# Writing out four looped stages of a six-stage kernel item by item

### What is the reference?

```python
def _layer(x, wqkv, qs, ksc, wo, lg, lb, w1, b1, w2, b2):
    h = shift_token(x)                    # second half of the features from the token before
    q, k, v = split(h @ wqkv)             # 8 heads of 64
    q, k = rotary_xpos(l2norm(q) * qs, l2norm(k) * ksc)
    x = x + local_attention(q, k, v) @ wo # windows of 64, each looks at itself and the one before
    h = layernorm(shift_token(x)) * lg + lb
    a, g = split(h @ w1 + b1)             # 341 columns each
    return x + (a * gelu(g)) @ w2 + b2
```

### Which lines change?

The loop is replaced by the steps that it stood for, on every engine, in all four stages.

```diff
@@ -243,12 +243,7 @@
 
             def on(i):
                 return tuple(0 <= i + s < NB for s in (1, 0, -1, -2))
-            for i in range(-1, 2):
-                step(i, i % 2, on(i))
-            with eng.Fori(2, NB - 3, 2) as i:
-                step(i, 0, on(2))
-                step(i + 1, 1, on(2))
-            for i in range(NB - 2, NB + 2):
+            for i in range(-1, NB + 2):
                 step(i, i % 2, on(i))
```

### What did one profiled run look like?

The page is one execution under the profiler, slowest core; times in us unless marked ns, Lnnn a source line. Parts: engine busy times, 40 slices in busy tenths (PEclk is TensorE's granted clock), DMA queues, the critical chain, the costliest instruction groups (busy, mean ns, idle before and its releaser), DMA issues.

```text
span 3027.8 us, 120517 instructions
## 1 busy us (share of the span) xinstructions
PE 2754.2 (91%) x50306; PEld 1963.3 (65%) x50306; DVE 1881.8 (62%) x3667; ACT 1588.1 (52%) x3236; POOL 1267.9 (42%) x944
## 2 busy tenths in 40 slices
PE   3999999998799999998699999997869999999788
PEld 2777777776466666665466666665756666666577
DVE  3677767674355555553577777774647777777565
ACT  1444444443244444343477777773327777777533
POOL 3434344441000000000577777761236777776444
PEclk9899999999699999999899999998989999999999
DMA  1000000000011111110211111111221111111133
GB/s 31 22 20 25 23 22 25 20 23 15 25 31 32 28 30 33 32 31 19 60 38 36 35 35 38 36 33 51 79 80 33 38 35 35 36 38 36 34 106 101
DMA packets 233846, 113.34 MB, mean 37 GB/s; under 512 B 90768, under 2 KB 223952, under 8 KB 233488
## 3 DMA queue, kind: packets, MB, share of 16 engines
q1 hardware_dynamic: 216080, 99.53, 12.6%
q10 hardware_dynamic: 17408, 8.39, 0.9%
HBM read 60.41 MB, written 29.36 MB: 30 GB/s over the span
## 4 chain that ended last, share of the span: by engine, by line
PE 75%; DMA 8%; ACT 7%; issue 3%; SPq 3%; DVE 2%; POOL 1%; DVEq 0%; ACTq 0%; POOLq 0%
PE bank L733 10%; PE t_ps L715 9%; DMA hs<-h_d 7%; PE nat L693 6%; PE nat L954 5%; ACT wpT L1244 4%; PE nat L940 4%; PE t_ps L672 4%; PE t_ps L980 4%; PE nat L968 4%; PE bank L980 4%; PE nat L931 4%; PE bank L793 3%; PE bank L834 2%; PE t_ps L1004 2%
## 5 line engine op out<-in xcount | busy, mean ns | idle before, releaser
L1131 ACT ACTIVATE pT<-t_ps 128x1024 f32<-128x1024 f32 (+3 forms) x512 | 360.2, 703 | 545.3 <-PE t_ps L715 542.1
L1358 DVE TENSOR_REDUCE negmax<-nat 128x8 f32<-128x512 f32 (+3 forms) x256 | 380.3, 1485 | 269.7 <-PE nat L693 269.7
L569 POOL TENSOR_TENSOR rot<-rot 128x512 f32<-128x512 f32 x256 | 323.4, 1274 | 349.8 <-DVE rot L1539 342.8
L715 PE MATMUL t_ps<-qT,kT 32*64 32x256 f32 (+1 forms) x8192 | 383.9, 302 | 4.4 <-issue 4.3
L1238 ACT ACTIVATE wprobs<-nat,wbias,q_rn 128x128 f32<-128x128 f32 x1024 | 371.2, 476 | 4.7 <-DVE wbias L1566 4.7
L504 POOL TENSOR_TENSOR rstd<-vare,neg_half 128x2 f32<-128x2 f32 x64 | 44.6, 697 | 644.6 <-DVE vare L1401 644.6
L693 PE MATMUL nat<-kT,qT 32*64 32x64 f32 (+1 forms) x8192 | 263.1, 312 | 1.0 <-issue 1.0
L1371 DVE RECIPROCAL inv<-bank 128x256 f32<-128x256 f32 x64 | 112.5, 1757 | 243.8 <-PE bank L733 243.8
L715 PEld LDWEIGHTS t_ps<-qT,kT 32*64 32x64 f32 x8192 | 230.9, 135 | 27.1 <-issue 6.8
L1561 DVE TENSOR_REDUCE wnegmax<-nat 128x8 f32<-128x1024 f32 x128 | 155.9, 1218 | 118.2 <-PE nat L931 118.2
L954 PEld LDWEIGHTS nat<-wv,wpT 128*64 128x64 f32 x4096 | 131.6, 139 | 107.9 <-ACT wpT L1244 74.8
(11 more groups left out here) (166 smaller groups left out, 5994.9 us busy)
## 6 DMA issues: line engine op xcount, KB each, us to landing
wv<-wv SPq DMA_DIRECT2D x128, 130.0 KB, 2.3
hx<-h_d SPq DMA_DIRECT2D x96, 128.0 KB, 2.5
x_d<-res SPq DMA_DIRECT2D x64, 128.0 KB, 2.1
h_d<-hy SPq DMA_DIRECT2D x64, 128.0 KB, 1.9
hs<-h_d SPq DMA_DIRECT2D x96, 64.0 KB
xt<-in_x SPq DMA_DIRECT2D x32, 128.0 KB, 2.2
xr<-in_x SPq DMA_DIRECT2D x32, 128.0 KB, 2.3
qT<-negmax_T SPq DMA_DIRECT2D x256, 4.0 KB
```

What stands on the lines that cost most here:

```text
L569: tt(rot[:, t, a], rot[:, t, a], rot2[:, t, a], ALU.add).then_inc(S(f"c_rs{t}{a}"), 1)
L715: last = mm(t_ps[QC * j:QC * j + QC, r % 2, qs * k:qs * k + qs], kT[rows, m, g if layer == 0 else 0, QC * jc:QC * jc + QC], qT[rows, m, g, ...
L1131: nc.scalar.activation(pT[:, m % 2, p0:p0 + 4 * qs].rearrange("p (r s) -> p r s", r=2), t_ps[:, :, 0:2 * qs], ACT.Exp).then_inc(S("e"), 1)
L1358: v.tensor_reduce(negmax[:, :, :, c], nat[:, :, 0:2 * keys].rearrange("p r (k s) -> p r k s", k=2), axis=AX, op=ALU.max, negate=True).then ...
```

### What were the times without the change?

| What | Value |
|---|---|
| median of three runs | 3036.72 us (3035.39 to 3036.87) |
| the profiled execution's own time | 3029.6 us |
| its span | 3027.8 us |
| TensorE busy over the span | 2754.2 us (91%) |
| TensorE busy in 60 us of C0 (1740 to 1800) | 56.86 us |
| TensorE busy in 60 us of D0 (2100 to 2160) | 53.27 us |
| TensorE busy in 60 us of stage B (1200 to 1260) | 59.67 us |
| granted TensorE clock in all three of these | 1.00 |
| DMA queue for instructions (q8), whole span | 303 packets, 4.96 MB |
| the same in 1600 to 2000 (C0) and in 2100 to 2220 (D0) | none |
| chain that ended last, 1700 to 2250: loads of hs | 22.4% |

### Did it help?

Faster: a run takes 1.3% less time than it did.

The kernel with the four stages written out took 2997.66 us (median of 6 runs, 2994.12 to 3004.14) against 3036.8 us for the kernel before, run beside it (6 runs, 3034.47 to 3049.18). The ratio is 0.9868, 95% interval 0.9848 to 0.9887: 1.3% faster, 34 to 46 us.

What follows compares the result with a forecast made beforehand. Local-attention stages were taken as bound by TensorE, gated stages by the sync engine's serial load-and-wait loop. Gains of 17 us each, 34 us in sum, less 3 us for code fetch, gave 3006 us, between 2988 and 3024.

Steps and rivals of the forecast that it cites:

- 17 us for the attention stages: Local-attention stages: looped items at 18.38 us, written out 18.07; 0.31 us x 56 = 17 us, all on the path.
- 17 us for the gated ones: Gated stages: 14 us from the loads plus shorter waits and other issues; at most 31 us possible, 17 taken.
- 3 us for code to fetch: Gated stages: code transfers share the queues with the loads on the chain, so 3 us were taken off.
- The price of a written-out item: Attention stages: the first written-out item after the loop takes 18.07 us, against 18.38 us for looped ones.
- 14 us for the loads: Gated stages, sync engine: first to third load 1.05 us looped, 0.80 written out; 0.25 x 56 = 14 us.
- 3 more, for waits and other issues: Gated stages: the 4.95 us interval also holds waits and issues that shorten, so 17 us taken instead of 14.
- the forecast quarter of a microsecond: Gated stages: first to third load falls from 1.05 to 0.80 us an item, and the next item waits for it.
- strongest counter-argument: Gated stages: fetches delay each landing by some 0.9 us, costing 50 us against 20 gained, 3067 us; slower had chance 0.07.
- That fetching keeps up: Written-out code arrives in time where work is queued: a written-out stage fetched 1.38 MB in 400 us, TensorE 99% busy.

### Why was the prediction right?

The forecast was 3006 us, between 2988 and 3024; measured were 2997.66 us, 39 us less than before where 31 were forecast. The forecast added up 17 us for the attention stages and 17 us for the gated ones, and took off 3 us for code to fetch.

**The main cause.** Every wait and every DMA address of the looped steps cost its engine extra register instructions (two small ones stand before each load of the gated part, and were gone after), and each stage's chain runs through one or two such engines; written out, those instructions are gone. With only the sync engine written out the kernel is 0.45% faster and only the gated stages move; with all the others written out, and not the sync engine, it is 0.85% faster and the attention stages have their whole gain. With the loop kept and its turn lengthened from 2 to 14 steps, so that 14 turns a stage become 2 and the registers stay, the time stays too (ratio 1.0011), though about 9 us of it are stalls at the change of turns that the two-step loop doesn't have. The branch is the small part: an attention item takes 18.31 us within the long turn, 18.37 on the mean of the two-step loop, and 18.06 written out, so 0.25 of 0.31 us are registers and 0.06 the branch and what goes with it, about 0.13 us a turn. In the gated stages of the long turn the stretch from the first to the third load keeps its looped length, 1.05 and 1.03 us against 0.78 written out.

**The attention stages, 17 us forecast, were right.** The price of a written-out item was read from the last written-out step of the kernel before, 18.07 us against 18.38 us in the loop. The changed kernel has 18.06 us, and its two inner parts are 17.3 us shorter. The reading held because a kernel that writes out the ends of its loop holds its own experiment. What it did not tell is whose instructions they were: with VectorE alone written out the item is 18.20 us, since VectorE's addition, which the next scores wait for, starts 0.2 us sooner; with TensorE alone 18.25 us, since its own wait before the product with v is shorter.

**The gated stages, 17 us forecast, came out in sum.** The forecast read 14 us for the loads from the trace (0.25 us an item) and chose 3 more, for waits and other issues, of the 17 that it held possible. The stretch from first to third load lost the forecast quarter of a microsecond (1.03 to 0.78 us), and the instructions between landing and first load gave another 0.15 us, so 0.40 us of the sync engine's own time per item, 22 us over 56. The traces suggest that the landings give part of it back, which the forecast did not have. Take the sync engine's time from one landing to the next third load, 1.26 us looped or 0.86 us written out, off the intervals from item to item: the landing takes 3.49 to 3.69 us in the five traces in which that engine loops two steps a turn (mean 3.58), and 3.70 to 3.74 in the two in which it is written out (mean 3.73). The 3.69 are those of the first trace of the kernel before, so the step of 0.15 us rests on the means of few traces. Net 0.40 - 0.15 = 0.25 us an item, 14 us over 56, near what the sync engine alone measured (13.6 us, 9 to 18). So a gain that the forecast put too low and a loss that it left out nearly cancel, and that the sum of this part came out at 17 us in the inner parts was in part luck. The profile shows the third load's issue taking longer when it follows more closely, 0.95 us on the mean of D0 after against 0.78 and 0.72 in the two traces before; what makes it so was not isolated. The Trainium skill, page DMA: Bandwidth & Descriptors, section Anatomy of one DMA — SWDGE (gpsimd) path, puts most of the fixed 2 us of a transfer that GpSimd issues into the receipt of the last byte. The loads here are issued by the sync engine, and no run separates that part.

**What was mis-sized.** The 3 us taken off for code fetch was for a cost that no trace shows: the changed D0 fetched 9 packets of code (q8 and q14) in 90 us, on queues of their own and not on that of the loads. The forecast's strongest counter-argument was that fetches delay every landing by 0.9 us; the mean landing is 3.7 us against 3.6. That fetching keeps up was read from a stretch of stage A with TensorE called 99% busy; it is 98% there (391.65 of 400 us), which changes nothing. Missing was the shortening outside the inner parts, about 4 us over the four stages in the traces. Some of that is scatter, as the end of C1, from its thirty-first item on, took 57.3 and 60.7 us in two traces of the same kernel, so it could not have been read from the rows. The inner parts gave the 34 us that the two terms add up to before the 3 us are taken off, the whole stages 38 us in the traces, and the measured times 39 us (34 to 46).

**What stays open.** Whether the engines besides the sync engine give anything in the gated part. With all of them written out its load intervals are 4.78 and 4.75 us, against 4.81 and 4.83 in one trace of the kernel before and 4.95 and 4.90 in the other; the scatter covers it. TensorE is now 57.1 of 60 us busy in the gated part (2100 to 2160 us). Before, it was 53.3 in one trace and 56.9 in the other, so that share scatters too. It leaves 2.9 us of idle TensorE for 13 items, by which some 0.2 us an item or 12 us over 56 is the most that is still to be had there, by this estimate.

```profile
2100.00:2160.00 60.00, 56.93 (x341) 46.67 (x340) 40.41 (x141) 20.69 (x51) 17.83 (x25) 1.00 0.32 84
...
2100.00:2160.00 60.00, 57.10 (x341) 46.53 (x340) 40.81 (x144) 21.66 (x54) 18.60 (x26) 1.00 0.33 87
```

The first row is from the second trace of the kernel before, the other from the kernel after. A row gives, after the stretch and its length, the busy us of TensorE's products and weight loads, VectorE, ScalarE and GpSimd, then granted clock, DMA share and GB/s.

### What carries over to other kernels?

The loop with counts and addresses in registers cost here about 0.1 to 0.2 us for each wait or load that stood on the chain (0.40 us for a wait and three loads, 0.17 for VectorE's part, 0.12 for TensorE's), and TensorE, busy for 57 of 60 us, didn't hide it, since the chain passed through another engine's sequencer. Look for the loop's written-out first and last steps in the same trace: their length against that of the looped steps is the gain of writing all out, and lengthening the turn from 2 to 14 steps brought none of it. If code size matters, write out only the engine that the chain runs through: the sync engine's program, a few instructions per item, gave a third of the whole gain.

### What did the runs show that was not expected?

A backward branch was cheap with the short body and dear with the long one. In the two-step loop it costs some 0.13 us a turn, and both instruction queues, q8 and q14, are idle from 1600 to 2000 us. With 14 steps a turn the two items at the one change of turns cost 20.63 + 20.38 - 2 x 18.31 = 4.4 us in C0, with TensorE idle for 2.42 us; the instruction queues moved 11 packets in the 20 us around it (1745 to 1765), and 1 to 4 in each 20 us from 1500 to 1740:

```profile
q14 instruction: 8, 0.07, 1.2%
q8 instruction: 3, 0.05, 1.0%
```

The Trainium skill, page Runtime: NRT & Kernel Launch, section Instruction fetch mechanics, says that a taken branch to a target outside what the engine holds forces a DMA fetch before execution can go on. The stall and the packets agree with that, and so does its absence in the short loop; that the fetch is what holds TensorE is not shown beyond this. The Trainium skill gives this in the same section as one reason why kernels prefer full unrolling; here the fetch was not what the two-step loop cost, since it fetched nothing in 400 us of C0, and the registers were.

Nearly all attention items of the two-step loop alternate between 18.33 or 18.34 and 18.41 to 18.45 us in both traces of the kernel before and in the one with the sync engine written out, while the landings of the gated part scatter by 0.1 us an item between executions of one kernel. A small effect is read off the first in one trace and not off the second.
